# First chunk, first group and first weights of each stage loaded in the stage before it, and the bound's flag made an integer by TensorE and VectorE

### Which function is being tuned?

```python
B, T, D, H = 4, 2048, 256, 16            # HD = D // H = 16
x = layernorm(x + L0_attn(x))            # causal; scores = alpha * tanh(q k / beta) + two bilinear
                                         # terms of 6 features each (f g); softmax; @ v; @ out_w.T
x = layernorm(x + L0_ffn(x))             # x @ int4(kernel) + bias + (x @ a) @ b
x = layernorm(x + L1_attn(x))            # causal, rotary q and k, scores = q k / 4, softmax
x = layernorm(x + L1_ffn(x))             # sigmoid(xr W_r) * (relu(xk W_k)^2 W_v), xr and xk mixed
                                         # with the token before
```

### What was edited?

A set of buffers outlives the stages: one chunk of q, k and values, (f and g until the end of attention 0), one weight matrix, one group of o and x. Setup issues the loads of the projection's x and weights. The projection, behind its third group, and the middle stage, behind its last group but one, issue the loads of chunk 0 of the attention to come. Half a set before its end, each attention issues the first weight and first group of the stage behind it. In setup, two loops of 16 small VectorE operations become one operation each. The bound's flag is an integer from the start, and the block that copied it is gone; in the middle stage the maximum over partitions is taken by two TensorE transposes and a VectorE reduction in place of a GpSimd all-reduce, and the biased copy x1b has one buffer in place of two.

```diff
+            first = kn["first"]
+            for gq in range(GB):
+                sp.dma_start(first["xt"][:, gq], w_first["xt"][:, :, gq * TG:(gq + 1) * TG]).then_inc(kn["first_x_in"][gq], 16)
+                if gq == 0:
+                    for name in ("w12", "wq", "wk", "wv"):
+                        sp.dma_start(first[name][:], w_first[name]).then_inc(kn["first_w_in"], 16)
...
-            for h in range(H):
-                ch.link(dve, dve.tensor_tensor(prod[:, h], tr[:], tw[:, h:h + 1, :].to_broadcast([NF, 6, 7]), ALU.mult))
+            ch.link(dve, dve.tensor_tensor(prod[:], tr[:].unsqueeze(1).to_broadcast([NF, H, 6, 7]), tw[:].unsqueeze(2).to_broadcast([NF, H, 6, 7]), ALU.mult))
             ch.link(dve, dve.tensor_reduce(mh[:], prod[:], AX.X, ALU.add))
-            for h in range(H):
-                ch.link(dve, dve.tensor_scalar(kn["C"][:, h, 0:6], kn["ident"][0:NF, 0:6], sc[0:NF, 6:7], None, ALU.mult))
+            ch.link(dve, dve.tensor_scalar(kn["C"][:, :, 0:6], kn["ident"][0:NF, 0:6].unsqueeze(1).to_broadcast([NF, H, 6]), sc[0:NF, 6:7], None, ALU.mult))
...
-            ch.link(dve, dve.tensor_scalar(kn["wide"][:, 0:1], bnd[:, 2:3], -1.0, 1.0, ALU.mult, ALU.add))
+            ch.link(dve, dve.tensor_scalar(bnd[:, 3:4], bnd[:, 2:3], -1.0, 1.0, ALU.mult, ALU.add))
+            ch.link(dve, dve.tensor_copy(kn["wide"][:, 0:1], bnd[:, 3:4]))
...
-        w_in, x_in = ph.sem("w_in"), [ph.sem(f"x_in{i}") for i in range(GB)]
+        w_in = ph.sem("w_in") if rope else kn["first_w_in"]
+        x_in = [ph.sem(f"x_in{i}") for i in range(GB)] if rope else kn["first_x_in"]
...
-            for gq in range(GB):
+            for gq in range(GB if rope else 0):
...
+                    if G == 2 and not rope:
+
+                        for first in range(NTL):
+                            stored(sp, first)
+                        v_out.wait(sp, 0, 0)
+                        load_ahead(sp, kn, 0)
...
+def load_ahead(eng, kn, layer):
+
+    sem = kn["ahead_in"][layer]
+    SR = QROWS if layer == 0 else QROWS + 3
+    st = {"q": kn["q0"][0:SR], "k": kn["k0"][0:SR]}
+    if layer == 0:
+        st.update(f=kn["f0"][:], g=kn["g0"][:])
+        eng.dma_start(kn["g0"][FROWS:FROWS + 3], kn["ones_d"][:, 0:TG]).then_inc(kn["ahead_ones"][layer], 16)
+    else:
+        eng.dma_start(kn["k0"][QROWS:QROWS + 3], kn["ones_d"][:, 0:HQ * TG].rearrange("p (h t) -> p h t", h=HQ)).then_inc(kn["ahead_ones"][layer], 16)
+    load_stacks(eng, kn, layer, 0, 0, 0, st, sem)
+    eng.dma_start(first_shift(kn, layer), kn["shift_d"][:, 0:HQ, 0:TG]).then_inc(sem, 16)
+    eng.dma_start(kn["v0"][:], kn["v_d"][0, :, 0:CB, :]).then_inc(sem, 16)
+
+
+def first_shift(kn, layer):
+    return kn["f0"][FROWS:FROWS + 3] if layer == 0 else kn["q0"][QROWS:QROWS + 3]
...
+def load_stage(eng, kn, layer, wo, x_d):
+
+    eng.dma_start(kn["wo0"][:], wo).then_inc(kn["stage_in"][layer][0], 16)
+    eng.dma_start(kn["o0"][:], kn["o_d"][0:D, 0:TG].rearrange("(c p) t -> p c t", p=P)).then_inc(kn["stage_in"][layer][1], 16)
+    eng.dma_start(kn["x0"][:], x_d[0:TG, :].rearrange("(t p) d -> p t d", p=P)).then_inc(kn["stage_in"][layer][2], 16)
...
-                sp.dma_start(g_s[FROWS:FROWS + 3], kn["ones_d"][:, 0:KU * TG].rearrange("p (u t) -> p u t", u=KU)).then_inc(ones_in, 16)
+                sp.dma_start(g_r[FROWS:FROWS + 3], kn["ones_d"][:, 0:(KU - 1) * TG].rearrange("p (u t) -> p u t", u=KU - 1)).then_inc(ones_in, 16)
             else:
-                sp.dma_start(k_s[QROWS:QROWS + 3], kn["ones_d"][:, 0:KU * HQ * TG].rearrange("p (u h t) -> p u h t", u=KU, h=HQ)).then_inc(ones_in, 16)
-            for n in range(QU):
+                sp.dma_start(k_r[QROWS:QROWS + 3], kn["ones_d"][:, 0:(KU - 1) * HQ * TG].rearrange("p (u h t) -> p u h t", u=KU - 1, h=HQ)).then_inc(ones_in, 16)
+            for n in range(1, QU):
                 load(n)
-                if layer == 0 and n == 0:
+                if layer == 0 and n == 1:
...
+                if S == N - NST // 2:
+
+                    for u in range(2):
+                        o_out.wait(sp, u, GB * NHQ // 2 - 1)
+                    load_stage(sp, kn, layer, *after)
...
-        flag = ph.sb("flag", [P, 1], I32)
-        flagged = ph.sem("flagged")
...
-        with nc.Block() as block:
-            @block.vector
-            def _(dve):
-                dve.tensor_copy(flag[:], kn["wide"][:, layer:layer + 1]).then_inc(flagged, 1)
-                dve.wait_ge(flagged, 1)
...
-            wide = pe.value_load(flag[0:1, 0:1], min_val=0, max_val=1)
+            wide = pe.value_load(kn["wide"][0:1, layer:layer + 1], min_val=0, max_val=1)
...
+        x1b = ph.sb("x1b", [P, TT, D])
...
-            sp.dma_start(wo[:], w["wo"]).then_inc(wo_in, 16)
-            load(0)
...
+                if i == NG:
+
+                    for first in range(4):
+                        stored(sp, first)
+                    v_out.wait(sp, 0, 0)
+                    load_ahead(sp, kn, 1)
...
+            pe.wait_ge(fold, 1)
+            pe.transpose(ps[0:1, NORM, 0:P], top[:, 0:1], kn["ident"][:])
+            pe.transpose(ps[0:1, NORM, P:2 * P], top[:, 1:2], kn["ident"][:]).then_inc(flag, 1)
...
-            dve.tensor_tensor(top[:, 6:7], top[:, 2:3], top[:, 3:4], ALU.mult).then_inc(flag, 1)
+            dve.tensor_reduce(top[0:1, 2:4], ps[0:1, NORM, 0:2 * P].rearrange("p (n t) -> p n t", n=2), AX.X, ALU.max).then_inc(flag, 1)
             dve.wait_ge(flag, 2)
-            dve.tensor_scalar(top[:, 7:8], top[:, 6:7], (BOUND * 4 / 1.05) ** 2, None, ALU.is_le).then_inc(flag, 1)
+            dve.tensor_tensor(top[0:1, 6:7], top[0:1, 2:3], top[0:1, 3:4], ALU.mult).then_inc(flag, 1)
             dve.wait_ge(flag, 3)
-            dve.tensor_scalar(kn["wide"][:, 1:2], top[:, 7:8], -1.0, 1.0, ALU.mult, ALU.add)
+            dve.tensor_scalar(top[0:1, 7:8], top[0:1, 6:7], (BOUND * 4 / 1.05) ** 2, None, ALU.is_le).then_inc(flag, 1)
+            dve.wait_ge(flag, 4)
+            dve.tensor_scalar(top[0:1, 5:6], top[0:1, 7:8], -1.0, 1.0, ALU.mult, ALU.add).then_inc(flag, 1)
+            dve.wait_ge(flag, 5)
+            dve.tensor_copy(kn["wide"][0:1, 1:2], top[0:1, 5:6])
...
-                    r2.wait(pool, (i - 2) * 2 + 1)
+                    r2.wait(pool, (i - 1) * 2 + 1)
                     for t in range(TT):
-                        ins = pool.tensor_tensor(x1b[:, i % 2, t], x1[:, i % 2, t], bias[:], ALU.add)
+                        ins = pool.tensor_tensor(x1b[:, t], x1[:, i % 2, t], bias[:], ALU.add)
...
-            pool.wait_ge(fold, 1)
-            pool.partition_all_reduce(top[:, 2:4], top[:, 0:2], P, bass.bass_isa.ReduceOp.max).then_inc(flag, 1)
...
+        kn.update(q0=sb("q0", [QROWS + 3, HQ, TG], BF16), k0=sb("k0", [QROWS + 3, HQ, TG], BF16), v0=sb("v0", [P, CB, HQ * VW]),
+                  wo0=sb("wo0", [P, DC, D]), o0=sb("o0", [P, DC, TG]), x0=sb("x0", [P, TT, D]))
...
+        with ExitStack() as stage:
+            kn["f0"], kn["g0"] = (stage.enter_context(nc.sbuf_tensor(n, shape, BF16)) for n, shape in (("f0", [FROWS + 3, HQ, TG]), ("g0", [FROWS + 3, TG])))
+            with ExitStack() as first:
+                kn["first"] = {n: first.enter_context(nc.sbuf_tensor(f"first_{n}", shape, F32)) for n, shape in
+                               (("wq", [P, DC, D]), ("wk", [P, DC, D]), ("wv", [P, DC, D]), ("w12", [P, DC, NF]), ("xt", [P, GB, DC, TG]))}
+                setup_phase(nc, kn, {"tw": a["tw"], "tr": a["L0_attn_transforms"], "kernel0": chunked(a["L0_ffn_kernel"]), "scalars": a["scalars"]}, w0)
+                project_phase(nc, kn, 0, w0, None, NB=1)
+            row_max_phase(nc, kn, 0, w0)
+            attend_phase(nc, kn, 0, w0, (chunked(a["wo0"]), x0))
```

More of the change, by code:

```diff
@@ L293, in project_phase @@
         fold, flag = ph.sem("fold"), ph.sem("flag")
-        wq_s, wk_s, wv_s = (ph.sb(n, [P, DC, D]) for n in ("wq", "wk", "wv"))
+        wq_s, wk_s, wv_s = (ph.sb(n, [P, DC, D]) if rope else kn["first"][n] for n in ("wq", "wk", "wv"))
         XU = 2 if rope else GB
-        xt = ph.sb("xt", [P, XU, DC, TG])
+        xt = ph.sb("xt", [P, XU, DC, TG]) if rope else kn["first"]["xt"]
         parts = ph.sb("parts", [P, RP, 3, TG], BF16)
@@ L307, in project_phase @@
         else:
-            w12_s, f12 = ph.sb("w12", [P, DC, NF]), ph.sb("f12", [NF, 2, TG])
+            w12_s, f12 = kn["first"]["w12"], ph.sb("f12", [NF, 2, TG])
         n_w = 16 * (5 if rope else 4)
@@ L662, in attend_phase @@
         ones_in = ph.sem("ones_in")
-        stacks_in = [ph.sem(f"stacks_in{u}") for u in range(QU)]
+        stacks_in = [kn["ahead_in"][layer]] + [ph.sem(f"stacks_in{u}") for u in range(1, QU)]
         qk = ph.count("qk")
@@ L673, in attend_phase @@
         o_out = ph.stores("o_out", 2, HQ)
-        q_s = ph.sb("q", [SR, QU, HQ, TG], BF16)
-        k_s = ph.sb("k", [SR, KU, HQ, TG], BF16)
-        v_s = ph.sb("v", [P, KU, CB, HQ * VW])
+        q_r = ph.sb("q", [SR, QU - 1, HQ, TG], BF16)
```

(69 more changed lines are left out.)

37 lines of the change are left out of this document (16 added, 21 removed).

### What does the profiler show before the change?

One profiled execution on the slowest core, in us unless ns is written; L12 is line 12 of the kernel. 1 busy time (PEld: TensorE's weight loads), 2 busy tenths in 40 slices (PEclk: granted clock), 3 DMA queues, 4 the chain that ended last, 5 costly groups with the idle time before them and its releaser, 6 DMA issues. The chain is left out here.

```text
span 4008.8 us, 62634 instructions
## 1 busy us (share of the span) xinstructions
PE 3672.8 (92%) x22198; PEld 1461.8 (36%) x22198; DVE 2511.1 (63%) x4421; ACT 3494.0 (87%) x2970; POOL 623.3 (16%) x659
## 2 busy tenths in 40 slices
PE   5699999999999999999998799879999999999797
PEld 2233333333333333323232566522222222222576
DVE  5588888888888888887877567623232323232576
ACT  2599999999999999999999466579999999999466
POOL 3112111221122111200000355500000000000232
PEclk9799999999999999999999899989999999999899
DMA  4421322232222232121210577532222222121331
GB/s 145 121 77 59 89 84 81 61 90 77 86 68 72 82 91 72 55 78 48 63 41 12 167 198 187 139 85 85 61 84 61 84 61 85 61 84 39 117 97 51
DMA packets 274746, 340.52 MB, mean 85 GB/s; under 512 B 40142, under 2 KB 207918, under 8 KB 274161
## 3 DMA queue, kind: packets, MB, share of 16 engines
q1 hardware_dynamic: 274420, 336.38, 28.7%
HBM read 207.97 MB, written 128.25 MB: 84 GB/s over the span
## 5 line engine op out<-in xcount | busy, mean ns | idle before, releaser
L1011 DVE SCALAR_TENSOR_TENSOR att_prob<-att_tanh,alpha,ps 128x512 f32<-128x512 f32 x2176 | 1515.1, 741 | 399.8 <-ACT att_tanh L931 200.4
L856 PE MATMUL ps<-att_q,att_k 99*128 99x512 bf16 (+5 forms) x5120 | 1132.9, 350 | 85.4 <-DMA att_v<-v_ones 60.2
L889 PE MATMUL ps<-att_prob,att_v 128*32 128x512 f32 (+3 forms) x10240 | 1166.7, 540 | 2.2 <-ACT att_prob L942 2.1
L931 ACT ACTIVATE att_tanh<-ps,rbeta 128x2048 f32<-128x2048 f32 x544 | 1084.8, 1994 | 71.2 <-PE ps L856 67.2
L937 ACT ACTIVATE att_prob<-ps 128x1024 f32<-128x1024 f32 x1088 | 1054.3, 1021 | 26.0 <-PE ps L856 9.9
L942 ACT ACTIVATE att_prob<-att_prob 128x2048 f32<-128x2048 f32 x544 | 1053.8, 1937 | 10.9 <-DVE att_prob L1011 10.4
L866 PE MATMUL ps<-att_f,att_g 75*128 75x512 bf16 (+3 forms) x2560 | 782.0, 353 | 89.1 <-DVE att_prob L1011 79.1
L856 PEld LDWEIGHTS ps<-att_q,att_k 96*128 96x128 bf16 (+1 forms) x5120 | 413.1, 98 | 895.3 <-ACT att_prob L937 427.6
L994 DVE TENSOR_TENSOR att_prob<-att_prob,keep 128x512 f32<-128x512 f32 (+1 forms) x320 | 187.5, 586 | 580.5 <-ACT att_prob L937 579.4
L866 PEld LDWEIGHTS ps<-att_f,att_g 75*128 75x128 bf16 x2560 | 226.7, 97 | 841.9 <-DVE att_prob L1011 797.5
L889 PEld LDWEIGHTS ps<-att_prob,att_v 128*32 128x32 f32 x10240 | 218.8, 108 | 370.7 <-ACT att_prob L937 142.0
(11 more groups left out here) (162 smaller groups left out, 2937.5 us busy)
## 6 DMA issues: line engine op xcount, KB each, us to landing
att_v<-v_ones SPq DMA_DIRECT2D x128, 256.0 KB
att_k<-k_parts SPq DMA_DIRECT2D x128, 192.0 KB
att_q<-q_parts SPq DMA_DIRECT2D x128, 192.0 KB
att_k<-k_parts SPq DMA_DIRECT2D x128, 128.0 KB
att_q<-q_parts SPq DMA_DIRECT2D x128, 128.0 KB
o_t<-att_on SPq DMA_DIRECT2D x512, 32.0 KB, 1.8
v_ones<-mid_vs SPq DMA_DIRECT2D x64, 256.0 KB, 3.3
v_ones<-att_vs SPq DMA_DIRECT2D x96, 128.0 KB, 2.7
```

Source lines behind the costliest of these rows:

```text
L856: mm = pe.matmul(ps[:, bank, col:col + w], keys, q_s[:, n % QU, h, q0:q0 + w], start=True, stop=True)
L889: mm = pe.matmul(ps[VW * h:VW * (h + 1), O0 + n % 2, q0:q0 + w], v_s[:, c % KU, kb % CB, h * VW:(h + 1) * VW], prob[:, S % R, h, col:col + ...
L931: th.done(act.activation(tanh_s[:, S % 2], ps[:, QK0:QK0 + HQ], ACT.Tanh, scale=kn["rbeta"][:, 0:1]))
L1011: sc.done(dve.scalar_tensor_tensor(prob[:, S % R, h], tanh_s[:, S % 2, h], kn["alpha"][:, 0:1], ps[:, E0 + h % 2], ALU.mult, ALU.add))
```

### How fast was the old version?

| what | value |
|---|---|
| median of 3 runs | 4008.07 us (4007.91 to 4014.32) |
| profiled execution: time, span | 4010.9 us, 4008.8 us |
| busy share: TensorE, ScalarE, VectorE, GpSimd | 92%, 87%, 63%, 16% |

### Faster or slower?

The edit saved 1.1% of the run time.

The kernel after takes 3965.69 us (median of 4 runs, 3963.76 to 3966.22) against 4010.91 us before (median of 4 runs, 4007.91 to 4014.32): ratio 0.9889, 95% interval 0.9876 to 0.9901. The profiled execution's span is 3963.6 us against 4008.8 us, 45.2 us less. The forecast of 3966 us met the total to a third of a microsecond; its terms did not. It took 42 us off 4008.07 us, the median of three runs of the kernel before; the gain measured against the median of four is 45.2 us.

What follows compares the result with a forecast made beforehand. ScalarE paces both attentions, TensorE nearly the projection; the gain lies in idle time at five seams on the path to the end. 12 + 13 + 9 + 8 = 42 us off, giving 3966 us, range 3954 to 3980.

Steps and rivals of the forecast that it cites:

- Projection, 12 us from shorter setup and waiting weights: Projection seam: setup ends about 7 us earlier, TensorE starts some 6 us sooner after it, zero stores may eat 1: gain 12.
- Attention 0, 13 us from loads that no longer stand in front of the second chunk: Attention 0's start: second chunk lands some 13 us earlier, vanished flag block brings 2, SyncE's 15 projection loads cost 2: gain 13.
- Middle and last stage, 4.5 us each from the first group's loads: Start of both stages: the first matmul's wait for o, about 5.2 us behind the first issue, goes: 4.5 each, 9 together.
- Attention 1, 8 us from loads that no longer stand in front of the second chunk and from a shorter flag and test: Attention 1's second chunk: 5.2 us of first-chunk issues gone from ahead of it, flag and test some 2 us shorter: gain 8.
- The strongest way to end slower: SyncE's early issues hold back stores that barriers await, while waits move to the second chunk: adds 18 us, 4026 us; slower 0.02.

### Why was the prediction right in its total, with one term too high and one gain missed?

The main cause of the 45 us is that the seams between the stages became shorter: with the maximum's all-reduce put back, so that only the loads, setup, the flag and the one x1b buffer differ from the kernel before, the time was 3976.10 us, 35 us below its 4011.51 us. The other 10 us are the all-reduce's, nearly all of it (9.1 us) in a stage that the change of the maximum does not touch; put into the kernel before alone, the new maximum gave 7.4 us. How the 35 us divide among the seams is read from one trace of each kernel; of these parts only the loads for attention 0 were undone alone. That the forecast 3966 us is the measured 3965.69 us is luck: one term was about 8 us too high, a gain of 9 us was missing from the sum, and the 42 us were taken off 4008.07 us where the gain of 45.2 us counts from 4010.91 us.

- **Projection, 12 us from shorter setup and waiting weights: right.** Setup's two loops of 3.56 and 4.03 us became 0.85 and 0.26 us, the first matmul came at 29.00 us in place of 41.65, and with nothing loaded ahead in the projection its last store was issued by 95.84 us in place of 108.83: 13.0 us.

- **Attention 0, 13 us from loads that no longer stand in front of the second chunk, with 2 us off for the 15 loads that SyncE issues in the projection instead: wrong, the term that was mis-sized.** These loads cost not 2 but 8.2 us: with them the projection's last store was issued at 104.08 us, without them at 95.84 us. The step left the queue's gaps to swallow most of these issues. The gaps are too short: the stores of one group take 9.9 us of the queue, of the 14.4 us that a group lasts, and the loads need 10.1 us more. What this seam gained beyond the projection's 13.0 us is 5.0 us (18.0 us at the second chunk's scores), and of that the loads ahead gave 1.5 us by the trace: without them the second chunk's scores started at 128.73 us, with them at 127.19 us. The other 3.5 us come from the vanished flag block (projection's last issue to the attention's first took 10.97 us before and 9.65 us without loads ahead) and, for the rest, from the weights that no longer stand between the first two chunks. Taken from in front of the second chunk, the 10 us of issues were put in front of the barrier, on the same queue: both sides lie on the path.

- **Middle and last stage, 4.5 us each from the first group's loads: right for the last stage (4.85 us at its first residual sum), 2.9 us for the middle stage.** There the lead had grown by 4.1 us at TensorE's first matmul, but its first 16 matmuls took 6.51 us in place of 5.32, at a mean granted clock of 0.59 of the full 2.4 GHz in the first 20 us, against 0.67 before.

- **Attention 1, 8 us from loads that no longer stand in front of the second chunk and from a shorter flag and test: right, 7.1 us.** The two parts that the step names, 5.2 us and some 2 us, add to 7.2 us, not 8. The loads ahead are issued from 2555.47 to 2560.74 us, in a gap that SyncE had, and the next store follows at 2561.56 us; its second chunk's scores come 31.9 us earlier where the middle stage's last stores came 24.8 us earlier.

- **The last stage behind its first group, nothing forecast: 9.1 us gained (279.4 to 270.3 us).** The forecast had no term for the new maximum but, at most, a share in the shorter flag and test, and took no account of what the GpSimd all-reduce leaves behind. In the trace before, two pool configurations stand in front of the all-reduce (5.6 us from them to it) and two more in front of the first arithmetic GpSimd operation behind it, which came over 1,100 us later in the last stage: 7.1 us in which VectorE and TensorE wait, and then, after TensorE's 6.29 us of idling, eight matmuls of 5.91 us in place of 3.60, at a granted clock of 0.62 in place of 1.00. The all-reduce alone put back into the kernel after gave 279.4 us and 3976.10 us; the change of the maximum alone in the kernel before gave 270.8 us and 4004.10 us against 4011.51; and with the all-reduce kept, one multiplication of 128x1 on GpSimd in attention 1 took the configurations and 7.0 us upon itself, and the last stage fell to 270.0 us. The Trainium skill's "GPSIMD Engine Reference", section "Instruction dispatch", says that the first call of a freshly loaded kernel pays for loading its code, about 6 us (5.95 measured), with no instruction in the profile. The traces here are near that for the middle stage's all-reduce (5.6 to 6.1 us from the configurations to it, in the four runs that have it) and show 6.7 to 7.6 us from the other pair to the first arithmetic operation behind an all-reduce.

- **The strongest way to end slower, stores held back by the early issues for 18 us in all: half present.** The stores were held back in the projection, by 8.2 us; in the middle stage the early issues fell into a gap of SyncE, and in the attentions the three loads for the next stage took 1.4 us of the queue with the next store over 14 us later, so no store was delayed there.

### What carries over to other kernels?

Loading ahead pays where the issuing queue has room in the stage in front; count that queue's issues per group against the group's length first, for here a queue that was two thirds full with stores (9.9 of 14.4 us) gave back 8.2 us at the barrier of the 10 us that the next stage saved (13.3 in place of 23.2 us from its first issue to the second chunk's scores). Where GpSimd waits with the reason "issue" behind an all-reduce, even one of 1,100 us before, look for pool configurations among its sequencer's instructions; where another engine waits for it, use TensorE and VectorE for a maximum over partitions, or put a small arithmetic operation where GpSimd is not waited for. And a total that is met proves no term: read the lead at one point of each stage.

### What did the runs show of the hardware that was not expected?

A GpSimd copy of 128x1 (0.19 us) behind an all-reduce ran without a pool configuration, a multiplication of the same size did not: two pool configurations and 7.0 us stood in front of its 0.18 us. The same pair stands in front of the projection's first GpSimd subtraction, behind setup's all-reduce, before and after the change (36.4 us, the operation at 43.16 us after), where VectorE waited 3.1 us for it and TensorE not at all.
